# Lightning Q, o and the O projection of a core's own 64 tokens as (column half, token) on 128 partitions

## The chip, the cores and the metric

The kernel runs on one Trainium2 chip, as the same program on 8 cores that exchange nothing. Each core takes half of the 128 tokens of one of the four batch entries ("own" tokens, 64 of them) and reads its own copy of all weights. The metric is the time on the device in microseconds (us) of the slowest of the eight cores. Lower is better.

## The reference, cut to what matters

```python
x = x + cross_attention(layernorm(x), ctx_2048)       # one head of 1024, 2048 keys
x = x + lightning(layernorm(x))                       # below
x = x + ffn(layernorm(x))                             # ternary weights, int8 activations

def lightning(x):                                     # 16 heads of 64, causal, one chunk of 128
    q, k, v = x @ Wq, x @ Wk, x @ Wv
    q, k = rotary(q), rotary(k)
    o = ((q @ k.T) * decay) @ v                       # per head
    return rms_norm(o, rms_w) @ Wo

def ffn(x):
    h = silu(bit(x, w_gate)) * bit(x, w_up)
    return bit(rms_norm(h, ln_weight), w_down)
# bit(): activations quantized to 8 bits by their row's largest value,
#        weights to -1, 0, 1 by the mean of their absolute values over the whole matrix
```

K and V of the lightning attention are needed for all 128 tokens of the batch entry. Q, o, the O projection, the residual after it and the feed-forward block are needed for the own 64 tokens alone.

## The kernel before, in words

**Stages.** In order: cross attention over 2048 keys (to about 166 us), layer norm and transpose of x, the lightning attention (about 174 to 257 us), the O projection with the residual and the third layer norm (257 to 290 us), gate and up products (290 to 309 us), down product with rounding of its weights (309 to 339 us).

**Loads.** SyncE issues all weight loads from one list written out by `dma_order` (the constants `LOADS`, `GATE_BEFORE`, `UP_BEFORE`, `DOWN_BEFORE`). Two kinds stand in it. A projection weight unit (`ring<-wl`, L359, 512 KB: 128 rows of a 1024 by 1024 matrix) goes into a ring slot. In the lightning stage the ring has four slots, so each unit's load waits until TensorE has used the unit four places ahead (`unit_used`). A feed-forward tile (`ffn_raw<-wf`, L380, 1 MB) waits for its room. In this text LK0 to LK7, LQ0 to LQ7, LV0 to LV7 and WO0 to WO7 are the eight units of each lightning matrix, and D0 to D15 are the tiles of w_down. The list runs: LK, LQ and LV units with the last tiles of w_up between them, then LV1 to LV7, WO0 to WO3, D0 to D5, WO4 to WO7, D6 to D15. The queue is one list in order: a load that waits holds up all behind it. D12 and D13 also wait for the end of the O projection, D14 and D15 for gate products.

**The lightning attention on TensorE.** `transpose_tokens(1)` (L891), then the own rows of x are copied into PSUM by matmuls with a 64-column piece of the identity (L1000), twice, to both halves of the partitions. `project` (L902) makes K, Q and V: for each of 8 units, two matmuls with 128 columns of weights and 512 moving columns in fp32; each is recorded as two passes, so a unit is four records. Q is computed for all 128 tokens, though 64 of them are used. `transpose_features` (L908) transposes the rotated K. After LV0 comes `mean_weight(1)` (L962), a matmul that waits for VectorE's sum over w_up (`mean_sum`, L615). Then the rest of V, the transposes of Q (L1014), scores (L1024), the products with V (L1033, each head twice, for both halves of the partitions), transposes of o (L1041) and the O projection (L902 again, from `oT`).

**VectorE beside it.** It copies half of the transposed K (L783), rotates Q on 64 partitions by 1024 columns (`rotate`, L767 to L775), sums w_up's absolute means (L615) and from then on rounds w_up tiles (L644, L648) with ScalarE (L456).

**After the O projection.** PSUM banks 0 and 1 hold 128 by 1024, both halves of the partitions alike. VectorE scales and adds the residual (L811), takes the statistics (`layer_stats`, L653, L655), GpSimd makes the reciprocal root (L423, L425), VectorE subtracts the mean (L815), finds the largest value (L816), and quantizes the upper columns (L822, L823) while ScalarE does the lower ones (L557). TensorE meanwhile spreads the weight of the later norm over the partitions in four fp32 matmuls (L1050), and ScalarE copies them out (L552). TensorE transposes the quantized tokens (L1057), and gate and up products follow (L1068). They already run as pairs of 64-column matmuls.

**The end.** Absolute sums of D tiles are spread over ScalarE (L445) and VectorE (L605). The sum over w_down (`mean_sum(2)`, L615) needs the last of them, D15, which VectorE takes. Its result scales the rounding of w_down, which with the down product fills the time to the end.

Of the kernel before, what the change touches and what calls it, by code (L numbers as in the profile page):

```python
# [18 lines left out]
P = 128  # L25
# [11 lines left out]
NH = 16  # L37
# [89 lines left out]
def build(nc, x_in, mask, ctx, wx, bqk, bv, wl, wf, lnw_in, rmsw, rot_cos, rot_sin, decay, ident_in, swap_in, out):  # L127
    es = ExitStack()
    with es:
# [38 lines left out]
        otok = at("otok", 164, [P, E], F32)  # L168
        asb = at("asb", 160, [P, 2, 512], F32)
        xd = at("xd", 168, [P, E], F32)  # L170
        rot2 = at("rot2", 172, [P, E], F32)
        oT = at("oT", 172, [P, EB, P], F32)
# [5 lines left out]
        xn3 = at("xn3", 160, [P, E], F32)  # L178
        hw = at("hw", 160, [P, IH], F32)
        xq16 = at("xq16", 172, [P, E], I16)  # L180
        xqb = at("xqb", 174, [P, E], BF16)
# [20 lines left out]
        cosT = small("cosT", [P, HD])  # L202
        sinT = small("sinT", [P, HD])
        bias = small("bias", [P, 2 * EB])
        wrms = small("wrms", [P, EB])
        mhalf = small("mhalf", [P, 1])
        stats = small("stats", [P, 2, 6])
        mv = small("mv", [P, 2])
        vpe = small("vpe", [P, 1])
# [7 lines left out]
        ssq = small("ssq", [P, 1])  # L217
# [6 lines left out]
        isx = small("isx", [P, 1])  # L224
        scg = small("scg", [P, 1])
        scu = small("scu", [P, 1])
# [3 lines left out]
        hsum = small("hsum", [P, 1])  # L230
        hsc = small("hsc", [P, 1])
        yscale = small("yscale", [P, 1])
# [26 lines left out]
        ssq_ready = sem("ssq_ready")  # L259
        rstd_ready = sem("rstd_ready")  # L260
# [38 lines left out]
        xd_act, xd_dve = sem("xd_act"), sem("xd_dve")  # L299
# [9 lines left out]
        xd_kept = sem("xd_kept")  # L309
        xq16_done = sem("xq16_done")  # L310
# [33 lines left out]
        def _(sp):  # L344
# [9 lines left out]
            for kind, n in ORDER:  # L354
# [38 lines left out]
                if (kind, n) == ("a", UC[8]):  # L393
                    sp.dma_start(cosT[:], rot_cos).then_inc(rot_landed, 16)
                    sp.dma_start(sinT[:], rot_sin).then_inc(rot_landed, 16)
# [4 lines left out]
            for h in range(2):  # L400
                sp.dma_start(out[:, 512 * h:512 * h + 512],
                             xd[OWN * h:OWN * h + OWN, 0:512]).then_inc(out_landed, 16)
# [4 lines left out]
        def _(pool):  # L407
# [3 lines left out]
            for n, (v, scale, eps) in enumerate([(mv[:, 1:2], 1.0, 1e-5), (mv[:, 1:2], 1.0, 1e-5),  # L411
                                                 (ssq[:], 1.0 / E, 1e-5), (mv[:, 1:2], 1.0, 1e-5),
                                                 (hsum[:], 1.0 / I, 1e-6)]):
                if n == 2:

                    pool.wait_ge(ssq_ready, 1)
# [11 lines left out]
        def _(act):  # L428
# [89 lines left out]
            nc.scalar.copy(xd[:, 0:512], ps[:, 6, :]).then_inc(xd_act, 1)  # L518
# [9 lines left out]
            nc.scalar.copy(lqT[:].rearrange("p c t -> p (c t)"), ps[:, 4, :]).then_inc(lqT_done, 1)  # L528
# [4 lines left out]
            nc.scalar.copy(otok[:, 0:512], ps[:, 6, :]).then_inc(o_act, 1)  # L533
# [353 lines left out]
        def _(pe):  # L887
# [151 lines left out]
            for c in range(EB):  # L1039
                o = (c % 4) * P  # L1040
                ins = nc.tensor.transpose(ps[:, 4 - c // 4, o:o + P], otok[:, c * P:(c + 1) * P], ident[:])  # L1041
                if c % 4 == 3:
                    ins.then_inc(to_done, 1)
# [137 lines left out]
```

## Time and profile before

| what | us |
|---|---|
| median of 3 runs (lowest, highest) | 339.09 (338.40, 343.19) |
| profiled execution, span from the first to the last instruction on its slowest core (the only time shown of it) | 338.7 |
| spans of its eight cores | 328.4 to 338.7 |
| TensorE busy on that core | 265.2 (78%) |
| ScalarE busy | 171.8 (51%) |
| VectorE busy | 161.1 (48%) |
| GpSimd busy | 5.6 (2%) |
| data moved by DMA | 90.85 MB, mean 268 GB/s |

A span leaves out what lies before the first and behind the last instruction; the median stands 0.4 us above this one. Busy time alone does not say what bounds the kernel: its stages have different limits, so the views by stretch of time are the ones to read. PEclk in them is the granted TensorE clock as a share of full speed, 1.00 being 2.4 GHz and 0.50 being 1.2 GHz. DMA share is the mean busy share of the core's 16 DMA engines.

### The profile page before, as it was taken

The numbers are of one execution on the slowest core, as the hardware profiler recorded it, in microseconds if no ns is written. First come the engines' busy times: TensorE is split into PE (matmuls) and PEld (weight loads), VectorE is DVE, ScalarE is ACT, GpSimd is POOL, SyncE is SP. The second block draws the span as 40 slices with busy tenths as digits, with TensorE's granted clock in tenths as the row PEclk, the third lists the DMA queues.
The fourth block names the chain that finished last, engine by engine and source line by source line (L and its number), as shares of the span: only waits on it lengthen the run. The fifth ranks groups of instructions, "written<-read, shape, count | busy, mean of one in ns | idle before, by whom it ended". The sixth has DMA issues, their size and how long they took to land.

```text
span 338.7 us, 2478 instructions; the slowest of 8 cores (328.4 to 338.7 us)
## 1 busy us (share of the span) xinstructions
PE 265.2 (78%) x880; PEld 127.0 (37%) x880; DVE 161.1 (48%) x212; ACT 171.8 (51%) x180; POOL 5.6 (2%) x16
## 2 busy tenths in 40 slices
PE   0898895999959999998669776678887497793554
PEld 0644443544434455443224222234373142351311
DVE  2202111154203647877910030048958917688895
ACT  1202064171515358954009994227599114888893
POOL 1000000000000000000000000000000001001000
PEclk9999986688868888888757779987977967699598
DMA  7969999999999855899997999983899999980001
GB/s 190 337 191 227 358 341 341 272 341 363 300 332 275 310 183 189 235 309 327 319 368 240 313 327 343 331 304 121 265 302 317 335 350 355 353 332 0 0 2 31
DMA packets 19196, 90.85 MB, mean 268 GB/s; under 512 B 2664, under 2 KB 2920, under 8 KB 13040
## 3 DMA queue, kind: packets, MB, share of 16 engines
q1 hardware_dynamic: 19024, 90.13, 81.0%
q10 hardware_dynamic: 160, 0.56, 0.5%
q8 instruction: 7, 0.11, 0.1%
q14 instruction: 5, 0.04, 0.0%
HBM read 90.42 MB, written 0.26 MB: 268 GB/s over the span
## 4 chain that ended last, share of the span: by engine, by line
PE 54%; DMA 23%; DVE 13%; issue 4%; ACT 3%; POOLq 0%; POOL 0%; SPq 0%; ACTq 0%; DVEq 0%
PE ps L902 25%; DMA ring<-wl 13%; DMA ring<-ctx 10%; PE ps L930 10%; PE ps L952 9%; PE ps L908 5%; DVE tern L648 3%; DVE w L644 2%; ACT junk L445 2%; PE ps L1050 1%; PE ps L891 1%; PE ps L1000 1%; PE ps L1024 1%; DVE absacc L605 1%; DVE hid L836 1%
## 5 line engine op out<-in xcount | busy, mean ns | idle before, releaser
L902 PE MATMUL ps<-ring,xT 128*128 128x512 f32 x192 | 102.5, 691 | 10.8 <-DMA ring<-wl 10.8
L445 ACT ACTIVATE junk<-ffn_raw 128x2048 fp8e4<-128x2048 f32 x37 | 70.7, 1910 | 33.2 <-DMA ffn_raw<-wf 31.5
L902 PEld LDWEIGHTS ps<-ring,xT 128*128 128x128 f32 x192 | 41.1, 220 | 69.3 <-issue 50.1
L456 ACT ACTIVATE w<-ffn_raw,wscale 128x2048 int16<-128x2048 f32 x33 | 63.7, 1996 | 4.7 <-DVE wscale L622 4.7
L648 DVE TENSOR_SCALAR tern<-w 128x2048 fp8e4<-128x2048 int16 (+1 forms) x48 | 48.5, 1045 | 4.7 <-ACT w L456 4.0
L952 PE MATMUL ps<-ring,pT 128*128 128x512 f32 x60 | 35.8, 736 | 1.5 <-DVE pT L722 1.5
L908 PE MATMUL ps<-ident,ring 128*128 128x128 f32 x120 | 21.2, 336 | 19.8 <-DMA ring<-ctx 17.9
L930 PE MATMUL ps<-keysT,qT 128*128 128x512 f32 x64 | 33.3, 681 | 0.9 <-DVE keysT L677 0.9
L468 ACT COPY keysT<-ps 128x512 f32<-128x512 f32 x15 | 8.8, 586 | 40.4 <-PE ps L908 40.4
L908 PEld LDWEIGHTS ps<-ident,ring 128*128 128x128 f32 x120 | 17.9, 174 | 27.5 <-issue 14.8
L677 DVE COPY keysT<-ps 128x512 f32<-128x512 f32 x15 | 10.3, 690 | 33.1 <-PE ps L908 33.1
L605 DVE TENSOR_REDUCE absacc<-ffn_raw 128x1 f32<-128x2048 f32 x11 | 24.8, 2279 | 2.6 <-DMA ffn_raw<-wf 2.5
L902 PE MATMUL ps<-ring,oT 128*128 128x512 f32 x32 | 18.9, 758 | 6.7 <-DMA ring<-wl 5.4
L930 PEld LDWEIGHTS ps<-keysT,qT 128*128 128x128 f32 x64 | 13.7, 216 | 19.1 <-issue 19.1
L644 DVE TENSOR_SCALAR w<-ffn_raw,wscale 128x2048 int16<-128x2048 f32 x14 | 17.9, 1280 | 0.0
L952 PEld LDWEIGHTS ps<-ring,pT 128*128 128x128 f32 x60 | 12.9, 236 | 12.9 <-issue 11.0
L1068 PE MATMUL ps<-tern,xqT 128*64 128x512 fp8e4 x128 | 15.9, 415 | 0.7 <-ACT xqT L559 0.7
L1097 PE MATMUL ps<-tern,hqT 128*64 128x512 bf16 x64 | 11.7, 491 | 5.0 <-DVE tern L648 4.1
L902 PEld LDWEIGHTS ps<-ring,oT 128*128 128x128 f32 x32 | 7.7, 248 | 17.3 <-issue 9.6
L767 DVE TENSOR_TENSOR rot<-ps,cosT 128x1024 f32<-128x1024 f32 (+1 forms) x2 | 2.4, 1215 | 21.8 <-PE ps L902 21.8
L495 ACT ACTIVATE sc<-sc,negmax 128x512 f32<-128x512 f32 x4 | 2.9, 718 | 16.0 <-DVE negmax L707 16.0
L1068 PEld LDWEIGHTS ps<-tern,xqT 128*64 128x64 bf16 x128 | 7.7, 120 | 8.5 <-issue 2.2
(133 smaller groups left out, 159.7 us busy)
## 6 DMA issues: line engine op xcount, KB each, us to landing
ffn_raw<-wf SPq DMA_DIRECT2D x48, 1024.0 KB, 14.2
ring<-wl SPq DMA_DIRECT2D x32, 512.0 KB, 9.2
ring<-wx SPq DMA_DIRECT2D x24, 512.0 KB, 10.5
ring<-ctx SPq DMA_DIRECT2D x15, 512.0 KB, 8.3
sc<-mask SPq DMA_DIRECT2D x4, 256.0 KB, 11.5
x<-x_in SPq DMA_DIRECT2D x1, 512.0 KB, 3.9
vnew<-bv SPq DMA_DIRECT2D x1, 512.0 KB, 5.5
asb<-decay ACTq DMA_DIRECT2D x1, 512.0 KB, 4.1
```

Of the source, the lines that this page charges most:

```text
L445: nc.scalar.activation(junk[:], raw[f][:], ACT.Abs, accum_out=absacc[:, f:f + 1], saturate=False).then_inc(abs_act, 1)
L456: nc.scalar.activation(w16[r], raw[r][:].rearrange("p (h c) -> p h c", h=2), ACT.Copy, scale=wscale[:, m:m + 1]).then_inc(round_act, 1)
L605: nc.vector.tensor_reduce(absacc[:, f:f + 1], raw[f][:], AX.X, ALU.add, apply_absolute_value=True).then_inc(abs_dve, 1)
L644: link(nc.vector.tensor_scalar(w16[r], raw[r][:].rearrange("p (h c) -> p h c", h=2), scale, 1.0, ALU.mult, ALU.min))
L648: nc.vector.tensor_scalar(tern[r][:, :, :], w16[r], -1.0, 1.0, ALU.max, ALU.min, **clamp).then_inc(ternary, 1)
L677: ins = nc.vector.tensor_copy(keysT[:, 4:8, cols], ps[:, b + 1, :].rearrange("p (c t) -> p c t", c=4))
L902: ins = nc.tensor.matmul(ps[:, b + h, :], lhs[:, c, :], ring[SLOT[units[c]]][:, 512 * h:512 * h + 512], start=(c == 0), stop=(c == EB - 1))
L908: ins = nc.tensor.transpose(ps[:, b + c // 4, (c % 4) * P:(c % 4 + 1) * P], src[:, c * P:(c + 1) * P], ident[:])
L930: ins = nc.tensor.matmul(ps[:, 6, :], qT[:, c, :], keysT[:, c, :], start=(c == 0), stop=(c == EB - 1))
L952: ins = nc.tensor.matmul(ps[:, 2 + h, :], pT[:, c, :], values[:, 512 * h:512 * h + 512], start=(c == 0), stop=(c == BT - 1))
L1068: ins = nc.tensor.matmul(ps[OWN * t:OWN * t + OWN, b + ic, :], xqT[:, c, :], tern[f][:, c % 2, 512 * t:512 * t + 512], start=(c == 0), sto ...
L1097: ins = nc.tensor.matmul(ps[OWN * h:OWN * h + OWN, 2, :], hqT[:, j, OWN * t:OWN * t + OWN], tern[f][:, ib % 2, 512 * h:512 * h + 512], sta ...
```

## The change

Everything that belongs to the own 64 tokens from Q on is laid out as 128 partitions: partition 64 h + t holds column half h (512 columns) of token t. A matmul with 64 columns of tokens writes one half of the partitions, so a unit's two column halves go to the two halves of the partitions, as a pair of 64-column matmuls (`project_halves`), in place of two matmuls with 128 columns.

- Own rows of x: two matmuls in place of four, one copy out in place of two.
- Q and O projection by `project_halves`. The number of matmuls stays.
- Rotation of Q on 128 partitions by 512 columns. Its tables and those for K come as one tensor of 128 KB by one load, where two loads of 32 KB were.
- Each head's product with V once (16 matmuls in place of 32). Transposes of Q and o: 4 each in place of 8 each.
- o's copies, its square sum, the residual, statistics, subtraction, largest value and quantization work on 512 columns in place of 1024. ScalarE no longer quantizes half, nor copies the residual.
- Three row sums must now be joined over the two halves of the partitions: `across` multiplies by a swap matrix, for the square sum of o (before the O projection), for the statistics (behind it) and for the largest value. The last one stands in TensorE's order behind the four spreading matmuls.

```diff
+            def project_halves(units, b, chunks, lhs):
+                for c in chunks:
+                    wait_unit(pe, units[c])
+                    for h in range(2):
+                        ins = nc.tensor.matmul(ps[OWN * h:OWN * h + OWN, b, :], lhs[:, c, 0:OWN],
+                                               ring[SLOT[units[c]]][:, 512 * h:512 * h + 512],
+                                               start=(c == 0), stop=(c == EB - 1))
+                    ins.then_inc(unit_used, 1)
+            def across(src, b, n, done):
+                nc.tensor.matmul(ps[:, b, 0:n], swap[:], src, start=True, stop=True).then_inc(done, 1)
...
             for h in range(2):
-                for t in range(2):
-                    ins = nc.tensor.matmul(ps[OWN * t:OWN * t + OWN, 6 + h, :], ident[:, 0:OWN], x[:, 512 * h:512 * h + 512],
-                                           start=True, stop=True)
+                ins = nc.tensor.matmul(ps[OWN * h:OWN * h + OWN, 6, :], ident[:, 0:OWN], x[:, 512 * h:512 * h + 512],
+                                       start=True, stop=True)
             ins.then_inc(own_done, 1)
             project(range(ULK, ULK + EB), 0, range(EB), xT)
-            project(range(ULQ, ULQ + EB), 2, range(EB), xT)
+            project_halves(range(ULQ, ULQ + EB), 2, range(EB), xT)
...
-            for c in range(EB):
-                ins = nc.tensor.transpose(ps[:, 4, c * OWN:(c + 1) * OWN], rot2[0:OWN, c * P:(c + 1) * P], ident[0:OWN, 0:OWN])
+            for j in range(4):
+                ins = nc.tensor.transpose(ps[:, 4, j * P:(j + 1) * P], rot2[:, j * P:(j + 1) * P], ident[:])
...
+            pe.wait_ge(ident_landed, 32)
+            pe.wait_ge(ssq_ready, 1)
+            across(ssq[:], 7, 1, xswap_done)
             pe.wait_ge(oT_act, 1)
             pe.wait_ge(oT_dve, 1)
-            project(range(UWO, UWO + EB), 0, range(EB), oT)
+            project_halves(range(UWO, UWO + EB), 0, range(EB), oT)
+            pe.wait_ge(xstats_ready, 1)
+            across(stats[:, 0, :], 3, 6, xswap_done)
             pe.wait_ge(lnw_landed, 16)
             for ic in range(IC):
...
+            pe.wait_ge(xmax_ready, 1)
+            across(amax[:, 0:1], 3, 1, xswap_done)
...
-            rotate(rot2, 2, OWN).then_inc(qrot_done, 1)
+            rotate(rot2, ps[:, 2, :], 2, NH // 2).then_inc(qrot_done, 1)
...
-            link(nc.vector.scalar_tensor_tensor(xd[:], pair(0), rstd[:, 2:3], xd[:], ALU.mult, ALU.add))
-            layer_stats(xd)
+            dve.wait_ge(xd_act, 1)
+            link(nc.vector.scalar_tensor_tensor(xd[:], ps[:, 0, :], rstd[:, 2:3], xd[:], ALU.mult, ALU.add))
+            nc.vector.bn_stats(stats[:, 0, :], xd[:]).then_inc(xstats_ready, 1)
+            dve.wait_ge(xswap_done, 2)
+            link(nc.vector.tensor_copy(stats[:, 1, :], ps[:, 3, 0:6]))
+            nc.vector.bn_aggr(mv[:], stats[:].rearrange("p h s -> p (h s)")).then_inc(var_ready, 1)
...
-            link(nc.vector.tensor_reduce(amax[:, 0:1], xn3[:], AX.X, ALU.max, apply_absolute_value=True))
+            nc.vector.tensor_reduce(amax[:, 0:1], xn3[:], AX.X, ALU.max, apply_absolute_value=True).then_inc(xmax_ready, 1)
+            dve.wait_ge(xmax_ready, 1)
+            dve.wait_ge(xswap_done, 3)
+            link(nc.vector.tensor_tensor(amax[:, 0:1], amax[:, 0:1], ps[:, 3, 0:1], ALU.max))
...
-            link(nc.vector.tensor_scalar(xq16[:, 512:E], xn3[:, 512:E], s127[:, 0:1], 127.0, ALU.mult, ALU.min))
-            nc.vector.tensor_scalar(xqb[:, 512:E], xq16[:, 512:E], -128.0, 127.0, ALU.max, ALU.min).then_inc(xq_done, 1)
-            dve.wait_ge(xq16_done, 1)
-            nc.vector.tensor_scalar(xqb[:, 0:512], xq16[:, 0:512], -128.0, 127.0, ALU.max, ALU.min).then_inc(xq_done, 1)
+            link(nc.vector.tensor_scalar(xq16[:], xn3[:], s127[:, 0:1], 127.0, ALU.mult, ALU.min))
+            nc.vector.tensor_scalar(xqb[:], xq16[:], -128.0, 127.0, ALU.max, ALU.min).then_inc(xq_done, 1)
```

The list of loads, its order and the ring are not touched, nor what happens from the gate products on, but for a copy of the residual on ScalarE that falls away.

## Rows read from the trace of the kernel before

**Rows 1.** View by core: span, mean granted clock.

```profile
core 5: 338.7 us, clock 0.822
core 7: 338.7 us, clock 0.800
```

**Rows 2.** Busy time by stretch, core 5; last three columns: PEclk, DMA share, GB/s.

```profile
178.00:184.00 6.00, 6.00 (x12) 2.51 (x13) 0.52 (x1) 5.82 (x6) 0.00 (x0) 0.78 0.68 212
184.00:224.00 40.00, 30.05 (x54) 11.18 (x53) 3.64 (x4) 25.42 (x27) 0.00 (x0) 0.83 0.99 330
224.00:240.00 16.00, 13.29 (x35) 6.00 (x33) 13.40 (x16) 11.27 (x9) 0.00 (x0) 0.89 0.56 177
254.00:292.00 38.00, 26.14 (x64) 10.94 (x64) 25.50 (x32) 17.29 (x25) 2.03 (x4) 0.77 0.99 338
```

**Rows 3.** SyncE's issues of LQ7, LV0 and D15, each with its time to landing.

```profile
212.25 0.33 SPq L359 DMA_DIRECT2D ring<-wl  x1
...
DMA to landing us min/median/max: 7.8/7.8/7.8
...
214.93 0.33 SPq L359 DMA_DIRECT2D ring<-wl  x1
...
DMA to landing us min/median/max: 9.4/9.4/9.4
...
298.08 0.33 SPq L380 DMA_DIRECT2D ffn_raw<-wf  x1
...
DMA to landing us min/median/max: 6.4/6.4/6.4
```

**Rows 4.** Timeline of VectorE, core 5, the end of the sums.

```profile
306.25 2.28 DVE L605 TENSOR_REDUCE absacc<-ffn_raw 128x1 f32<-128x2048 f32 x1
...
308.63 0.17 DVE L615 TENSOR_REDUCE tot<-absacc 128x1 f32<-128x16 f32 x1
```

**Rows 5.** Chain that ended last, core 5, 170 to 340 us: start, length, what.

```profile
218.83 5.40 PE ps L902 x8
229.91 5.25 PE ps L902 x8
...
244.88 0.65 PE ps L1014 x8
...
257.25 3.59 PE ps L902 x4
260.87 10.50 DMA ring<-wl
...
271.41 10.19 PE ps L902 x16
281.60 4.31 PE ps L1050 x8
```

**Rows 6.** Timeline of TensorE, core 5: own rows into PSUM.

```profile
174.12 3.68 PE L1000 MATMUL ps<-x,ident 128*64 128x512 f32 x8 [0.87 <-DVE xT L663]
```

**Rows 7.** Busy time by stretch, core 5, at 1.2 GHz (columns as Rows 2).

```profile
170.80:177.60 6.80, 5.45 (x16) 2.42 (x16) 1.11 (x2) 0.59 (x1) 0.00 (x0) 0.50 1.03 372
...
257.00:260.50 3.50, 3.25 (x4) 1.51 (x5) 3.50 (x4) 3.50 (x3) 0.00 (x0) 0.52 0.89 307
```

**Rows 8.** Timeline of VectorE, core 5: rotation of Q, first of its operations, and w_up's sum.

```profile
225.74 1.21 DVE L767 TENSOR_TENSOR rot<-ps,cosT 64x1024 f32<-64x1024 f32 x1
...
229.32 0.15 DVE L615 TENSOR_REDUCE tot<-absacc 128x1 f32<-128x16 f32 x1
```

**Rows 9.** Timelines of VectorE and TensorE, core 5: last quantized columns; a swap matmul.

```profile
289.07 0.29 DVE L825 TENSOR_SCALAR xqb<-xq 128x512 bf16<-128x512 int16 x1 [1.04 <-ACT xq L557]
...
311.46 0.35 PE L1082 MATMUL ps<-hst,swap 128*128 128x2 f32 x2 [2.23 <-DVE hst L854]
```

**Rows 10.** Busy time by stretch, core 5, then core 4 (columns as Rows 2).

```profile
295.00:303.00 8.00, 8.00 (x78) 4.13 (x74) 5.33 (x6) 7.79 (x12) 0.00 (x0) 1.00 0.99 411
...
295.00:300.00 5.00, 0.60 (x3) 0.54 (x3) 4.63 (x9) 3.56 (x5) 0.00 (x0) 0.69 0.00 0
```

More of the change, by code:

```diff
@@ L229, in build @@
         hst = small("hst", [P, 2])
-        hsum = small("hsum", [P, 1])
-        hsc = small("hsc", [P, 1])
-        yscale = small("yscale", [P, 1])
+        scalars = small("scalars", [P, 10])
+        mhalf, vpe, ssq, ssum, isx, scg, scu, hsum, hsc, yscale = (scalars[:, n:n + 1] for n in range(10))
         assert base + at_small[0] <= nc.sbuf_usable_end, (base + at_small[0], nc.sbuf_usable_end)
@@ L540, in _ @@
             act.wait_ge(wrms_landed, 16)
-            for c in range(4):
-                ins = nc.scalar.activation(oT[:, c, :], ps[:, 4, c * P:(c + 1) * P], ACT.Copy, scale=wrms[:, c:c + 1])
+            for j in range(2):
+                for h in range(2):
+                    c = 4 * h + j
+                    ins = nc.scalar.activation(oT[:, c, :], ps[:, 4, j * P + h * OWN:j * P + h * OWN + OWN], ACT.Copy, scale=wrms[:, c:c + 1])
             ins.then_inc(oT_act, 1)
             act.wait_ge(to_done, 2)
+            act.wait_ge(ssq_ready, 1)
             act.dma_start(lnw[:], lnw_in).then_inc(lnw_landed, 16)
@@ L798, in _ @@
             dve.wait_ge(o_done, 1)
-            nc.vector.tensor_copy(otok[:, 512:E], ps[:, 7, :]).then_inc(o_dve, 1)
+            nc.vector.tensor_copy(otok[:, 256:512], ps[:, 7, 0:256]).then_inc(o_dve, 1)
             dve.wait_ge(to_done, 2)
             dve.wait_ge(wrms_landed, 16)
-            for c in range(4, EB):
-                ins = nc.vector.tensor_scalar(oT[:, c, :], ps[:, 3, (c - 4) * P:(c - 3) * P], wrms[:, c:c + 1], None, ALU.mult)
+            for j in range(2, 4):
+                for h in range(2):
+                    c = 4 * h + j
+                    ins = nc.vector.tensor_scalar(oT[:, c, :], ps[:, 3, (j - 2) * P + h * OWN:(j - 2) * P + h * OWN + OWN],
+                                                  wrms[:, c:c + 1], None, ALU.mult)
             ins.then_inc(oT_dve, 1)
+            dve.wait_ge(ssq_ready, 1)
+            dve.wait_ge(xswap_done, 1)
+            nc.vector.tensor_tensor(ssum[:], ssq[:], ps[:, 7, 0:1], ALU.add).then_inc(ssum_ready, 1)
             make_ternary(TERNARY["output"])
@@ L1029, in _ @@
             pe.wait_ge(v_dve, 1)
-            for h in range(NH):
+            for g in range(NH // 2):
                 for t in range(2):
-                    ins = nc.tensor.matmul(ps[OWN * t:OWN * t + OWN, 6 + h // 8, (h % 8) * HD:(h % 8 + 1) * HD],
+                    h = g + t * (NH // 2)
+                    ins = nc.tensor.matmul(ps[OWN * t:OWN * t + OWN, 6 + g // 4, (g % 4) * HD:(g % 4 + 1) * HD],
                                            asb[:, h % 2, (h // 2) * OWN:(h // 2 + 1) * OWN], vtok[:, h * HD:(h + 1) * HD],
@@ L1161 @@
         b, half = divmod(core, 2)
-        order, rot_cos, rot_sin, decay = _constants(half)
+        order, rot, decay = _constants(half)
         old = ctx[b, :KO, :]
```

109 lines of the change are left out of this document (48 added, 61 removed).

## The prediction, as it was made before the changed kernel was run

> **What bounds the kernel now.** I read the view by core first: cores 5 and 7 end last, at the same span [rows 1]. The steps are worked out on core 5. Next the busy time by stretch: behind the cross attention the DMA share is 0.99 from 184 to 224 us and again from 254 to 292 [rows 2]. No engine is close to that, so loading of weights sets the pace. Between, two stretches have room: 178 to 184 at 0.68 (32% of 6 us, 1.9 us unused) and 224 to 240 at 0.56 (44% of 16 us, 7 us unused) [rows 2]. What a faster TensorE can win is that room.
>
> Then the end. D15, the last tile, is issued at 298.08 and lands 6.4 us later, at 304.4 [rows 3]. VectorE starts its absolute sum at 306.25, 1.8 us late, because it has other work, and the sum over w_down follows at 308.63 [rows 4]. From there to the end are 30.1 us of rounding and down products that the change leaves as they are. So the time is: landing of D15, plus up to 1.8 us until VectorE takes it, plus 2.4 us, plus 30.1 us.
>
> Last the chain of waits, for what holds the loads up [rows 5]. A unit's load waits for a ring slot. Before 240 us the slots are held by TensorE: Q's last two units take it 5.40 us from 218.83, then V waits for the rotation of Q and the sum over w_up behind it, and goes on only at 229.91. In the O projection the order is turned about: WO4 is issued at 260.87 and lands at 271.4, behind D0 to D5, and only then four units take 10.19 us, to 281.6.
>
> **The change, part by part.** All prices are from the one profiled execution of 338.7 us; the median is 0.4 us above it, which I add at the end.
>
> *Do the halves run side by side?* The own rows are the only fp32 matmuls with 64 weight columns and 512 moving ones: 8 passes in 3.68 us [rows 6], at a clock of 0.50 [rows 7]. At 0.52 WO0's unit of four 128-column passes takes 3.59 us [rows 5, 7], 0.9 a pass, so eight in a row would be 7.2. Two passes of the own rows therefore share one slot of 0.92 us, and a pair of 64-column matmuls costs two slots, 1.84 us at 0.50 and half of it, 0.9, at 1.00. A unit of Q or of the O projection then costs 1.84 or 0.9 in place of 3.6 or 1.8. The own rows' pair moves the same operand through both halves; the new pairs move different ones, which these rows don't show (a rival below).
>
> *Own rows.* Two pairs become one: 1.84 us less on TensorE, before LK0. This hands slots to the loads earlier in the stretch with 1.9 us unused. As LK0 then falls more into the clock of 0.50, I count 1.4 us, between 0 (the loads don't profit) and 1.84. From 184 to 224 the loads are saturated and carry these 1.4 us through: LQ7 lands at 212.25 + 7.8 - 1.4 = 218.6, LV0 at 214.93 + 9.4 - 1.4 = 222.9 [rows 3].
>
> *Q.* LQ6 is waited for until 218.83 [rows 5], so lands at 217.4 now; two units at 1.84 end at 221.1, where 224.22 was: 3.1 earlier, of which 1.4 is told above. At full clock it would be LQ7's landing plus 0.9, 219.5. I take the slow clock, since TensorE has now more idle time.
>
> *From Q's end to V.* K's transposes and copy stay: from Q's end to the first step of the rotation, at 225.74 [rows 8], 1.5 us, some 0.9 more if the transposes meet half clock. The rotation of Q takes 3.6 us, from 225.74 to the sum at 229.32 [rows 8]; on half the columns of twice the partitions, 1.8 and some fixed cost, 2.0. So VectorE reaches the sum over w_up at 229.3 - 3.1 - 1.6 = 224.6, or 225.5 then. TensorE itself must do LV0 first: landing at 222.9, plus 2.6 (two units of V take 5.25 [rows 5]; 1.7 to 3.5 by the clock), 225.5, and the small matmul of the mean with its wait, 0.5. V goes on at about 226.0, where 229.91 was: 3.9 earlier, with 2.9 to 4.8 as bounds. The seven units behind it and their loads are unchanged, so WO0 to WO3 and D0, D1 and on are issued 3.9 us sooner. The rounding that D4 waits for starts from the same sum, so it moves along.
>
> *Scores to the O projection.* Half the products with V, half the copies, one swap more that waits for the square sum (behind it on TensorE is only WO0, whose operand ScalarE finishes after that sum): about 1 to 2 us less. It brings nothing of its own: the units WO4 to WO7 lie behind D0 to D5 in the one list and land when the stream brings them, 3.9 earlier.
>
> *O projection.* WO4 lands at 271.4 - 3.9 = 267.5, WO5 to WO7 (1.57 MB at 338 GB/s) 4.6 later. Four units at 1.84 end at 274.9 at the latest (281.6 before); at full clock WO7 is waited for and the end is 273.
>
> *Residual to quantized tokens: the new wait.* Before, from 281.6 to 289.4, 7.8 us [rows 9], 1.0 of it waiting for ScalarE's half. Now a VectorE step on 512 columns is 0.6 to 0.7 (1.21 for 1024 [rows 8]): residual and statistics 1.35, a swap 0.55 (0.35 for the matmul [rows 9] and its two hand-overs), copy and aggregate 0.5, subtraction and largest value 1.2: 3.6 us. But the swap of the largest value is queued behind four spreading matmuls, 4.31 us [rows 5], that can't start before the swap of the statistics at 1.9. So it runs at 6.2 at the earliest, and at 8.7 when the clock is 0.50 (eight passes of 0.85 to 0.9). Behind it on TensorE wait the transposes of the tokens and all gate products. With 0.55 for the swap and 1.6 for scale and quantization: 8.4 to 10.9 us in place of 7.8. This step becomes slower. It is covered while the O projection ends 6.7 earlier: the tokens are ready at 285.8 at the latest, 3.6 before the old time, about as far ahead as the stream. Without that cover it would cost 0.6 to 3.1.
>
> *Table load, 64 KB more:* 0.2 us at 330 GB/s, in a stretch far ahead; that its rows are longer goes against it. I take 0.
>
> **Sum.** D15's issue no longer waits for gate products, and the stream from 240 on is unbroken but no faster: D15 lands 3.9 earlier, less 0.3 because neighbours' streams move with it, so 3.6. Of the 1.8 us before VectorE takes it I count 0.6 for the slowest of eight cores, as only a core whose VectorE came late has it. 338.7 - 3.6 - 0.6 = 334.5, and 0.4 for the median: 334.9 us.
>
> **A rule against it.** Core 5 moves 338 GB/s while all cores load [rows 2], and 411 from 295 to 303, when core 4 moves none [rows 10]. Cores that load together thus seem to limit each other. The Trainium skill, HBM Reference, section Specifications (TRN2), says that two cores share one memory domain of some 716 GB/s, 358 for each when both stream, and that a core alone gets about 425. The trace agrees with 338 and 411. By the rule, room that both cores of a pair use at last could be paid back as a lower rate, which is the second rival; its price is worked out there from rows.
>
> **The rivals.**
>
> *1. The room closes further.* If the clock is 1.00 from Q's end on: LV0 takes 1.7 (0.9 less), V's next unit 1.7 in place of 3.5 (1.8 less; the two take 5.25 [rows 5]), the own rows give their full 1.84 (0.4 more), and D15's wait of 1.8 goes whole (1.2 more). 334.9 - 4.3 = 330.6. For it: 7 us are unused. Against it: the stretches at half clock are ones in which TensorE had just waited (0.87 us before the own rows [rows 6], and before WO0 for o's copies), and waiting grows.
>
> *2. Memory gives no more.* The stream goes on at the pace of all cores together; D15 lands 1 earlier and VectorE's 0.6 is won: 338.7 - 1.6 + 0.4 = 337.5. For it: 338 against 411. Against it: from 224 to 240 core 5 had 177 GB/s and a share of 0.56 [rows 2], so it asked for little, and was not held back.
>
> *3. The halves don't run side by side with different moving operands.* Then Q and the O projection cost as before. The own rows' 1.4 and the rotation's 1.6 stay; the longer residual step takes 0.6 back: 338.7 - 2.4 + 0.4 = 336.7. Gate and down products, in pairs already, speak against it.
>
> *4. Slower: TensorE stays at 1.2 GHz through V.* With less to do it may not rise. V's seven units, from 229.91 to 244.88 [rows 5], take 15.0; at 3.5 each they would take 24.5: 9.5 more, against 4.2 won: 338.7 + 5.3 + 0.4 = 344.4. It decides from the third additional slow unit on (1.8 each). Against it: V's units are what they were, and the second of them already ran at full clock (two in 5.25, one slow [rows 5]).
>
> **How the numbers follow.** Forecast 0.50, rival 1 0.23, rival 2 0.18, rival 3 0.04, rival 4 0.05. Two per cent, about what a measurement of this kernel can tell from no change, is 6.8 us: faster means below 332.3. Rival 1 lies there in four of five cases (0.18), the forecast in one of eight (0.06): faster 0.24. Slower is rival 4 with most units slow: 0.04. The rest, 0.72, is within 2%. The range takes in rival 1's middle and rivals 2 and 3, and the bounds of the V step: 330.0 to 339.0.
>
> **What would show it.** In the new profile: the own rows at 1.9 us; a Q unit at 0.9 to 1.9; V going on 3 to 5 us sooner after K; the DMA share of the stretch behind K's transposes above 0.56 or that stretch shorter; D15 landing near 301 on the slowest core; the swap of the largest value starting right behind the last spreading matmul, several us after the largest value itself; 30 us from the sum over w_down to the end. Wrong would be: D15 where it was, although V came sooner (rival 2); pairs at 3.6 or 1.8 (rival 3); or gate products that start later than the stream allows, so that the new wait sets the end.

## The result, and the profile after

The changed kernel takes 337.58 us (median of 18 runs, 335.56 to 339.13) where the kernel before takes 341.36 in 18 runs made beside them (338.40 to 343.44). The ratio is 0.9894 with a 95% interval of 0.9868 to 0.992: 1.1% faster, 3.6 us (2.7 to 4.5). The forecast was 334.9 after 339.09, a ratio of 0.9876 and 4.2 us. The absolute number is low mostly because the three runs shown of before stand 2.3 us under the median of the 18.

The view by core, changed kernel (span, mean granted clock), shows core 7 alone as the last one; core 5, its equal before [rows 1], is 1.6 us ahead of it.

```profile
core 5: 333.9 us, clock 0.789
...
core 7: 335.5 us, clock 0.763
```

Timeline of TensorE, changed kernel, core 5, from the own rows to V:

```profile
176.20 1.98 PE L1006 MATMUL ps<-x,ident 128*64 128x512 f32 x4 [0.88 <-DVE xT L649]
...
210.75 1.08 PE L904 MATMUL ps<-ring,xT 128*64 128x512 f32 x4 [2.08 <-DMA ring<-wl]
...
218.77 1.97 PE L904 MATMUL ps<-ring,xT 128*64 128x512 f32 x4 [2.09 <-DMA ring<-wl]
221.06 1.97 PE L904 MATMUL ps<-ring,xT 128*64 128x512 f32 x4 [0.32 <-DMA ring<-wl]
222.97 1.97 PE L915 MATMUL ps<-ident,rot 128*128 128x128 f32 x8
224.86 2.25 PE L895 MATMUL ps<-ring,xT 128*128 128x512 f32 x4
227.78 0.38 PE L969 MATMUL ps<-tot,ones 128*128 128x1 f32 x2 [0.67 <-DVE tot L601]
```

The own rows take 1.98 us in place of 3.68 [rows 6]. A unit of Q takes 1.97 at the low clock and 1.08 in the shortest row, where two took 5.40 [rows 5]. The halves do run side by side. The last two units each wait for their load, by 2.09 and 0.32 us: here the stream is late, not TensorE.

This execution reached the own rows 2.08 us later than the one before (176.20 against 174.12). As the mean of the eight cores they start at 172.0 before and at 172.6 in this execution; whether the one table load, which lies ahead of them and was counted as 0, has a part in that is not shown. So stages are counted from the start of the own rows from here on. On core 5, Q ends at 223.03 - 176.20 = 46.8, where it was 224.22 - 174.12 = 50.1. V goes on at 228.16 - 176.20 = 52.0 (the chain of core 5 below), where it was 229.91 - 174.12 = 55.8: 3.8 earlier, forecast 3.9.

Timeline of VectorE, changed kernel, core 5, the rotation of Q and the sum over w_up:

```profile
225.58 0.68 DVE L750 TENSOR_TENSOR rot<-ps,rot 128x512 f32<-128x512 f32 x1
...
227.56 0.16 DVE L601 TENSOR_REDUCE tot<-absacc 128x1 f32<-128x16 f32 x1
```

From the rotation's first step to the sum are 1.98 us, where they were 3.58 [rows 8]; forecast 2.0.

Busy time by stretch, changed kernel, core 5 (columns as in rows 2; the stretches lie 2 us later, with the own rows):

```profile
180.00:186.00 6.00, 6.00 (x12) 2.63 (x11) 0.00 (x0) 5.73 (x7) 0.00 (x0) 0.76 0.81 249
186.00:226.00 40.00, 27.58 (x62) 8.39 (x61) 4.67 (x6) 25.47 (x27) 0.00 (x0) 0.71 0.99 345
226.00:242.00 16.00, 14.46 (x37) 5.99 (x35) 14.50 (x18) 11.50 (x7) 0.00 (x0) 1.00 0.75 219
256.00:294.00 38.00, 24.55 (x98) 8.94 (x96) 22.69 (x28) 17.08 (x20) 1.74 (x3) 0.68 1.00 352
```

Against [rows 2], both stretches with room have filled up in part: the first from a DMA share of 0.68 to 0.81, the one at V from 0.56 to 0.75 (177 to 219 GB/s). The two full stretches are as full as before, and on this core they move no less (345 and 352 GB/s, where it was 330 and 338).

One core can mislead, so this table has the mean over the eight cores, in us behind the start of the own rows of each core. It is worked out from the traces, one execution each: before, the changed kernel, and the changed kernel twice more (c1 and c2 below, on two different chips). The mean's matmul is `mean_weight(1)`; the first unit of V behind it follows within 0.3 us.

```
                                     before   after     c1     c2
LQ7 lands                             44.8    43.9    44.8   44.4
transposes of K start (Q has ended)   47.6    46.0    46.7   46.5
LV0 lands                             49.6    48.5    49.3   49.1
mean's matmul after LV0 (V goes on)   53.2    50.7    51.5   51.8
transposes of Q start (V has ended)   67.2    63.6    65.0   65.4
WO4 lands                             93.6    90.4    92.0   93.1
O projection ends                    102.5    96.6    98.3   99.0
transposes of the tokens start       110.3   106.6   109.2  108.6
D15 lands                            128.1   125.3   127.1  128.2
sum over w_down                      131.2   128.0   130.0  130.8
end                                  161.6   158.3   160.3  161.1

DMA idle from LK3's landing to D15's   9.0     5.8     6.3    6.3
GB/s while busy, WO0 to D0 landing     328     316     306    298
```

Three executions of one kernel differ by 2.8 us at the end, as much as the change is worth. So the table is read for what all three share: V goes on earlier by 1.4 to 2.4, V has ended earlier by 1.8 to 3.6, DMA engines idle 2.7 to 3.2 us less. D15 is earlier by 2.8, 1.0 and not at all.

Then the end, on the slowest core, 7. First TensorE from the last four O units on, changed kernel:

```profile
267.06 6.69 PE L904 MATMUL ps<-ring,oT 128*64 128x512 f32 x16 [8.96 <-DMA ring<-wl]
...
275.33 0.43 PE L911 MATMUL ps<-stats,swap 128*128 128x6 f32 x2 [1.58 <-DVE stats L802]
275.69 6.77 PE L1060 MATMUL ps<-lnw 8*128 8x512 f32 x8
282.40 0.58 PE L911 MATMUL ps<-amax,swap 128*128 128x1 f32 x2
...
284.88 0.58 PE L1069 MATMUL ps<-identb,xqb 128*128 128x128 bf16 x4 [1.90 <-DVE xqb L819]
```

VectorE beside it, and at the end of the sums:

```profile
276.76 0.69 DVE L809 TENSOR_REDUCE amax<-xn 128x1 f32<-128x512 f32 x1
...
283.09 0.15 DVE L812 TENSOR_TENSOR amax<-amax,ps 128x1 f32<-128x1 f32 x1 [5.64 <-PE ps L911]
...
302.58 2.27 DVE L591 TENSOR_REDUCE absacc<-ffn_raw 128x1 f32<-128x2048 f32 x1
...
305.26 0.17 DVE L601 TENSOR_REDUCE tot<-absacc 128x1 f32<-128x16 f32 x1 [0.41 <-ACT junk L432]
```

And two stretches of it by busy time (columns as in rows 2):

```profile
267.00:273.80 6.80, 6.69 (x16) 1.55 (x16) 0.00 (x0) 0.17 (x2) 0.00 (x0) 0.54 1.00 355
275.70:282.40 6.70, 6.70 (x10) 2.26 (x9) 1.54 (x4) 1.76 (x3) 1.03 (x2) 0.53 1.01 346
```

The new wait is there as forecast. The largest value is known at 277.45, its swap starts at 282.40, right behind the spreading matmuls, and VectorE sits 5.64 us for it. From the end of the O projection at 273.75 to the quantized tokens at 284.74 (the last step starts at 284.44 in the chain below) are 11.0 us, where core 5 took 7.8 before [rows 5, 9]. Granted clock in both stretches is 0.53 to 0.54: TensorE, which had just waited 8.96 us for WO4, went through both at 1.2 GHz, and the spreading takes 6.77 us where it took 4.31 [rows 5].

From the sum at 305.26 to the end of the span, 335.5, are 30.2 us, 30.1 before.

What the end hangs on is in the chains of waits (start, length, what). The slowest core, 7:

```profile
267.06 6.72 PE ps L904 x16
...
275.77 6.70 PE ps L1060 x8
282.47 0.53 PE ps L911 x2
...
284.44 0.30 DVE xqb L819
...
286.14 16.41 PE ps L1079 x111
...
303.24 2.00 ACT junk L432 x2
305.35 0.74 DVE hid L830
```

And core 5, on which the forecast was worked out, with its going on at V:

```profile
227.56 0.17 DVE tot L601
...
228.16 3.56 PE ps L895 x8
...
267.60 1.97 PE ps L904 x4
269.58 4.61 PE ps L904 x12
274.21 0.33 SPq L368
274.58 21.28 DMA ffn_raw<-wf
295.88 2.01 ACT junk L432 x2
```

On core 5 the chain goes through tiles of w_down that wait their turn in the stream. On core 7 it goes through the new wait and the gate products behind it; D15, landed at 302.0 (issued at 294.2, 7.8 to landing), is summed 3.3 us later. So on the core that ends last the cover of the new wait is used up. What it costs is a question for the experiments.

### The profile page after: what moved, and what is told of

It is laid out like the page before. It is cut to its first block, busy times and chain, and to the rows that moved or that the text cites. A ratio compares the mean times of both kernels' runs of the same rounds, so it can differ in the third digit from the quotient of the medians.

```text
span 335.5 us, 2393 instructions; the slowest of 8 cores (325.0 to 335.5 us)
## 1 busy us (share of the span) xinstructions
PE 260.1 (78%) x838; PEld 120.4 (36%) x838; DVE 156.2 (47%) x212; ACT 170.1 (51%) x178; POOL 7.9 (2%) x16
## 4 chain that ended last, share of the span: by engine, by line
PE 59%; DMA 25%; DVE 10%; issue 2%; ACT 1%; POOLq 0%; POOL 0%; SPq 0%; ACTq 0%; DVEq 0%
PE ps L895 20%; DMA ring<-wl 14%; DMA ring<-ctx 10%; PE ps L937 10%; PE ps L959 9%; PE ps L915 5%; PE ps L1079 5%; PE ps L904 4%; DVE tern L634 3%; DVE w L630 2%; PE ps L1060 2%; PE ps L1029 1%; PE ps L884 1%; PE ps L1107 1%; ACT junk L432 1%
## 5 line engine op out<-in xcount | busy, mean ns | idle before, releaser
L895 PE MATMUL ps<-ring,xT 128*128 128x512 f32 x160 | 85.1, 692 | 5.4 <-DMA ring<-wl 5.3
L895 PEld LDWEIGHTS ps<-ring,xT 128*128 128x128 f32 x160 | 34.4, 220 | 52.5 <-issue 43.0
L959 PE MATMUL ps<-ring,pT 128*128 128x512 f32 x60 | 37.6, 767 | 1.5 <-DVE pT L708 1.5
L904 PE MATMUL ps<-ring,oT 128*64 128x512 f32 x32 | 12.5, 953 | 9.7 <-DMA ring<-wl 9.0
L1079 PE MATMUL ps<-tern,xqT 128*64 128x512 fp8e4 x128 | 18.5, 464 | 0.7 <-ACT xqT L548 0.7
L904 PE MATMUL ps<-ring,xT 128*64 128x512 f32 x32 | 12.3, 900 | 8.4 <-DMA ring<-wl 8.4
L1107 PE MATMUL ps<-tern,hqT 128*64 128x512 bf16 x64 | 12.7, 543 | 4.1 <-DVE tern L634 3.3
L750 DVE TENSOR_TENSOR rot<-ps,rot 128x1024 f32<-128x1024 f32 (+1 forms) x2 | 1.9, 950 | 25.8 <-PE ps L895 25.8
L1079 PEld LDWEIGHTS ps<-tern,xqT 128*64 128x64 bf16 x128 | 8.5, 132 | 10.4 <-issue 2.2
```

What stands on the lines that cost most here:

```text
L895: ins = nc.tensor.matmul(ps[:, b + h, :], lhs[:, c, :], ring[SLOT[units[c]]][:, 512 * h:512 * h + 512], start=(c == 0), stop=(c == EB - 1))
L904: ins = nc.tensor.matmul(ps[OWN * h:OWN * h + OWN, b, :], lhs[:, c, 0:OWN], ring[SLOT[units[c]]][:, 512 * h:512 * h + 512], start=(c == 0) ...
L959: ins = nc.tensor.matmul(ps[:, 2 + h, :], pT[:, c, :], values[:, 512 * h:512 * h + 512], start=(c == 0), stop=(c == BT - 1))
L1079: ins = nc.tensor.matmul(ps[OWN * t:OWN * t + OWN, b + ic, :], xqT[:, c, :], tern[f][:, c % 2, 512 * t:512 * t + 512], start=(c == 0), sto ...
L1107: ins = nc.tensor.matmul(ps[OWN * h:OWN * h + OWN, 2, :], hqT[:, j, OWN * t:OWN * t + OWN], tern[f][:, ib % 2, 512 * h:512 * h + 512], sta ...
```

## The experiments

Two readings compete. By the forecast the stream sets the end, and what TensorE gives back counts as far as it takes idle time out of the stream. By the other, the new wait has taken the stream's place. Each run has its ratio to the kernel before on the same chip, with its 95% interval; a difference between two kernels that ran side by side is that of their ratios, times the median of before.

### The change again, and its halves

Run c1 is the changed kernel once more.

> The changed kernel itself, for comparison with the three beside it on one chip. All theories: about 0.989 of the kernel before.

0.9916 (0.9883 to 0.9948), 336.84 us against 340.66. It repeats within the intervals.

Run e1 puts the part of Q alone into the kernel before: pairs, rotation and transposes of Q. Own rows twice and the O projection stay.

```diff
-            project(range(ULQ, ULQ + EB), 2, range(EB), xT)
+            project_halves(range(ULQ, ULQ + EB), 2, range(EB), xT)
...
-            rotate(rot2, 2, OWN).then_inc(qrot_done, 1)
+            rotate(rot2, ps[:, 2, :], 2, NH // 2).then_inc(qrot_done, 1)
```

> The kernel before with the Q part alone: Q projection as pairs of 64-column matmuls, rotation and transposes of Q on 128 partitions; own rows, o, O projection and residual as before. Theory A (the win is that V starts sooner and the load stream, which sets the end, runs ahead): V goes on about 2 us sooner and the time is 1.5 to 2.5 us less, ratio 0.993 to 0.996. Rival B (the win comes from the faster O projection, or from the shorter residual): no change, ratio 0.999 to 1.001.

0.9961 (0.9921 to 1.0), 338.81 us.

Run e2 is its complement: the changed kernel with Q as it was.

```diff
-            project_halves(range(ULQ, ULQ + EB), 2, range(EB), xT)
+            project(range(ULQ, ULQ + EB), 2, range(EB), xT)
...
-            rotate(rot2, ps[:, 2, :], 2, NH // 2).then_inc(qrot_done, 1)
+            rotate(rot2, pair(2, OWN), 2, NH, OWN).then_inc(qrot_done, 1)
```

> The changed kernel with the Q part undone: Q projection with 128 columns, rotation on 64 partitions. Theory A: what is left is the own rows' 0.9 us and the earlier O projection, which takes off up to 1 us of lateness at D15's sum; ratio 0.994 to 0.998, some 2 us slower than the changed kernel. Rival B: as the changed kernel, 0.989 to 0.991.

0.996 (0.992 to 1.0), 340.24 us. Each half is worth 1.3 to 1.4 us (0.39% and 0.40% of 340.66), and together 2.7, where the whole change gave 2.9 beside them. That fits parts that add up, with Q's part no larger than the rest; but both intervals reach 1.0, so with ±1.4 us neither half alone is shown to be faster, and no finer split is possible. The O projection's halves alone were not tried, since the layout of the residual hangs on them.

### Is the new wait the bound?

Run e4 does the spreading between WO3 and WO4, in time in which TensorE waits for loads anyway. The two swaps then follow the O projection with nothing between.

```diff
-            project_halves(range(UWO, UWO + EB), 0, range(EB), oT)
-            pe.wait_ge(xstats_ready, 1)
-            across(stats[:, 0, :], 3, 6, xswap_done)
+            project_halves(range(UWO, UWO + EB), 0, range(4), oT)
+            pe.wait_ge(ssum_ready, 1)
             pe.wait_ge(lnw_landed, 16)
             for ic in range(IC):
...
+            project_halves(range(UWO, UWO + EB), 0, range(4, EB), oT)
+            pe.wait_ge(xstats_ready, 1)
+            across(stats[:, 0, :], 3, 6, xswap_done)
```

> The changed kernel with the four spreading matmuls moved between WO3 and WO4, where TensorE waits 9 us for a load, so that the swap of the largest value is no longer queued behind them. All theories: the swap runs within 1 us of the largest value and gate products start 2 to 5 us sooner. Theory A: D15's landing sets the end, so 0 to 1 us less than the changed kernel, ratio 0.986 to 0.989. Rival C (the new wait sets the end): 2 to 4 us less, ratio 0.978 to 0.984.

0.9876 (0.9828 to 0.9925), 335.47 us. On another chip the same kernel ran beside the changed one again (c2), as run e11:

> The changed kernel again, beside the three others. 0.989 to 0.992 of the kernel before.

> The changed kernel with the spreading matmuls between WO3 and WO4, again. 1 to 1.5 us less than the changed kernel: 0.985 to 0.989 of the kernel before. If the first run's difference was chance: as the changed kernel.

c2 gave 0.9928 (0.9897 to 0.996), e11 0.9916 (0.9885 to 0.9947). Timeline of TensorE in e4, core 0:

```profile
254.42 5.90 PE L904 MATMUL ps<-ring,oT 128*64 128x512 f32 x16 [0.69 <-ACT oT L532]
260.26 3.69 PE L1058 MATMUL ps<-lnw 8*128 8x512 f32 x8
...
269.08 4.55 PE L904 MATMUL ps<-ring,oT 128*64 128x512 f32 x12 [5.12 <-DMA ring<-wl]
274.04 1.08 PE L904 MATMUL ps<-ring,oT 128*64 128x512 f32 x4 [0.42 <-DMA ring<-wl]
276.71 0.39 PE L911 MATMUL ps<-stats,swap 128*128 128x6 f32 x2 [1.58 <-DVE stats L802]
278.83 0.38 PE L911 MATMUL ps<-amax,swap 128*128 128x1 f32 x2 [1.74 <-DVE amax L809]
281.12 0.58 PE L1071 MATMUL ps<-identb,xqb 128*128 128x128 bf16 x4 [1.90 <-DVE xqb L819]
```

The swap of the largest value now follows it at once, and from the end of the O projection (275.12) to the transposes of the tokens are 6.0 us, where core 7 of the changed kernel took 11.1 (273.75 to 284.88). As means over the cores it is 6.2 us in e4 and in e11, where c1 and c2 took 10.9 and 9.6, and 7.7 before. The wait is gone, and the time moved by 1.4 us on one chip and 0.4 on the other, each less than its interval is wide. So the new wait by itself costs the end about a microsecond; with these intervals two are possible. The chain that ended last in e11, core 2, says what is left:

```profile
258.86 12.99 DMA ring<-wl
271.90 6.13 PE ps L904 x16
278.04 0.33 SPq L368
278.42 23.11 DMA ffn_raw<-wf
```

It is the stream, through WO4's landing and the tiles of w_down behind it. The chains of all cores say how near the two paths lie. Before the change, the chain runs through the spreading matmuls and on to the sum over w_down, with no load of w_down behind them, on two of the eight cores. In the changed kernel it runs so on two, three and two (this execution, c1 and c2), core 7 above among them, and in e4 and e11 on none. As a kernel that computes all, e4 beats the kernel before on both chips; that it beats the changed kernel is not shown.

### Delay the loads again

Run e5 does the own rows' pair four times over: three more pairs ahead of LK0.

```diff
-            for h in range(2):
-                ins = nc.tensor.matmul(ps[OWN * h:OWN * h + OWN, 6, :], ident[:, 0:OWN], x[:, 512 * h:512 * h + 512],
-                                       start=True, stop=True)
+            for b in (7, 6, 7, 6):
+                for h in range(2):
+                    ins = nc.tensor.matmul(ps[OWN * h:OWN * h + OWN, b, :], ident[:, 0:OWN], x[:, 512 * h:512 * h + 512],
+                                           start=True, stop=True)
```

> The changed kernel with the own rows made four times (8 matmuls of 64 columns in place of 2), so that K starts three pairs, 5.5 us, later. Theory A (what TensorE does before K sets when ring slots come free, and the load stream has no room to take a delay up): D15 lands 4.5 to 5.5 us later than in the changed kernel and the time is 4 to 5.5 us longer, ratio to the kernel before 1.003 to 1.008. Rival B (the loads between K and V take a shift up): less than 2 us, ratio below 0.998.

0.9997 (0.9946 to 1.0047), 342.72 us against 343.73. By the trace LK0 starts 5.64 us behind the first of the own rows, as the mean over the cores, where it was 1.92 in the next run on that chip (e6): 3.7 us of delay, 1.24 for each pair added, between the 1.97 and the 1.08 of such pairs above. Against the changed kernel's 0.9894 and 0.9928 the time rose by 3.5 or 2.4 us; but those are from other chips, and the changed kernel itself did not run on this one. The interval lies across both expectations, 1.003 to 1.008 and below 0.998. The traces of this chip, one execution each, show less: counted from the own rows, as means over the cores, LQ7 lands 1.6 us later than in e6 and in e7, LV0 1.3 and 2.0, D0 1.5 and 1.3. LK3 lands 3.5 to 4.5 us behind the own rows in e6 and e7, where it is 0.7 to 1.1 in the executions of the table. That TensorE, waiting for those loads anyway, takes up a part of the delay would explain it. So a part of the delay does reach the loads (1.3 to 1.5 of 3.7 us at D0); that it comes back nearly whole at the end is not shown.

### Take load off the stream

Run e6 loads half of D6, D11 and D14, 1.5 MB less; the other half of each tile is not computed from its own weights but from a repetition of the first. Run e7 does so with the early spreading of e4.

```diff
-                    sp.dma_start(raw[n][:], wf[n]).then_inc(ffn_landed[n % NG], 16)
+                    sp.dma_start(raw[n][:], wf[n][:, 0:1024] if n in HALF else wf[n]).then_inc(ffn_landed[n % NG], 16)
```

> The changed kernel with three tiles of w_down, D6, D11 and D14, loaded by half (their other half is left out and the first is used twice; 1.5 MB or 4.6 us of stream less, engine work the same). Stream alone sets the end: 4 to 4.6 us less than the changed kernel, ratio 0.977 to 0.981. Theory A with the new wait as the next bound: D15 lands 4 us earlier, but the gate and up products behind the swap of the largest value end no earlier, so 0.5 to 2 us less, ratio 0.985 to 0.990.

> The same half loads of D6, D11 and D14 with the spreading matmuls moved between WO3 and WO4. Theory A with the new wait as the next bound: that bound is gone, so nearly all of the 4.6 us comes through, 3 to 4.6 us less than with the move alone, ratio 0.974 to 0.979. Rival (something else, as ScalarE's sums or the rounding, is the next bound): 0 to 1.5 us less, ratio 0.983 to 0.988.

e6 gave 0.9867 (0.9821 to 0.9912), e7 0.9855 (0.978 to 0.993). Neither tells the theories apart, since the half loads were hardly shorter. In e7 a half tile landed 2.5, 3.1 and 2.4 us after its predecessor (means over the cores, from the trace), a whole one (D8 after D7) 3.0. The first 4 KB of every 8 KB row took nearly as long as all 8 KB. The edit did not do what it says.

So the loads were made again from one piece: the first half of each tile's bytes.

```diff
-                    sp.dma_start(raw[n][:], wf[n]).then_inc(ffn_landed[n % NG], 16)
+                    sp.dma_start(raw[n][:], wf[n].rearrange("p (h c) -> (p h) c", h=2)[0:P, :] if n in HALF else wf[n]).then_inc(ffn_landed[n % NG], 16)
```

> As the run with less to load, but the 512 KB of D6, D11 and D14 are one contiguous piece of memory in place of every other 4 KB, since the halves took as long to land as whole tiles. If contiguous halves take half the time, D15 lands 4 us earlier against WO7. Stream alone sets the end: 4 to 4.6 us less than the changed kernel. Theory A with the new wait as the next bound: 0.5 to 2 us less. Rival (a tile's landing time hangs on its number of rows, not its bytes): D15 lands no earlier, no change.

> The contiguous half loads with the spreading matmuls between WO3 and WO4. Theory A with the new wait as the next bound: 3 to 4.6 us less than with the move alone. Rival (another bound stands right behind the stream): 0 to 1.5 us less.

Now a half tile lands 1.4, 1.8 and 1.6 us after its predecessor in e10 and a whole one 3.2. e9 gave 0.9875 (0.9838 to 0.9913), 1.8 us less than c2 beside it (0.9928). e10 gave 0.9847 (0.981 to 0.9883), 2.4 us less than e11 (0.9916). Three half tiles then take 4.8 us in place of 9.7. So a shorter stream does make the kernel faster, with and without the new wait, but of its 4.9 us about half or less comes back. What comes due then in e9 is the new wait, as its chain on core 3 shows:

```profile
274.35 0.43 PE ps L918 x2
274.78 6.03 PE ps L1067 x8
...
284.49 17.08 PE ps L1086 x112
...
302.26 2.00 ACT junk L439 x2
```

The swap of the statistics, the spreading, then the gate and up products, and ScalarE's last sum behind them: no load stands in it. On seven of eight cores of e9 the chain runs through the spreading with no load of w_down behind it, in e10 on none. D15, whose issue waits for a gate product, lands 4.8 us behind D14 in e9 and 2.7 in e10, as means over the cores; and the sum over w_down stands 4.5 us behind D15's landing on cores 0 to 3 of e9, where c2 has 2.7 there. Early spreading let 1.0 us more through in the time (0.9875 to 0.9847), within the intervals. So the stream is one bound, and the new wait with the gate products stands right behind it. In e10 the sum still stands 3.8 us behind D15's landing, where e11 has 2.8, and VectorE takes D15 1.4 us behind its landing in place of 0.4; another order of its work was not tried.

### Take TensorE's half of V away

Run e8 leaves out the upper 512 columns of V, so TensorE has half as much to do from LV0 on, while all loads stay.

```diff
-                    for h in range(2):
+                    for h in range(1 if units[0] == ULV else 2):
```

> The changed kernel with the upper 512 columns of V left out: V's eight units cost TensorE half, some 7 us less. Rival D (TensorE's time in V goes straight to the end): 5 to 7 us less than the changed kernel, ratio 0.972 to 0.977. Theory A (only the room that the load stream still has can be won, 1.8 us between LV3 and WO0 and 0.6 behind it): 1 to 2.5 us less, ratio 0.984 to 0.989.

0.9831 (0.9735 to 0.9928), 339.12 us against 343.73, with an interval that reaches over both expectations. Timeline of TensorE in e8, core 7:

```profile
225.41 2.07 PE L895 MATMUL ps<-ring,xT 128*128 128x512 f32 x2 [2.46 <-DMA ring<-wl]
...
234.40 1.12 PE L895 MATMUL ps<-ring,xT 128*128 128x512 f32 x2 [1.15 <-DMA ring<-wl]
237.51 3.38 PE L895 MATMUL ps<-ring,xT 128*128 128x512 f32 x4 [1.99 <-DMA ring<-wl]
```

TensorE now waits for V's units behind LV0, by 1.15 and 1.99 us here and 2.9 as the mean over the cores, where it is 0.2 to 0.3 in the changed kernel; so it has stopped being what holds them. From V's going on to the transposes of Q it took 12.2 us (mean over the cores), where e6, the changed kernel up to there, took 12.9 on the same chip: half of the matmuls gone, 0.7 us shorter. Idle time of the DMA engines from LK3's to D15's landing is 4.4 us, in e6 5.6. So by the traces there is little room left at V, about one microsecond. By the ratios of the changed kernel on other chips (0.9894 to 0.9928) the run would be 2.2 to 3.3 us faster, more than that room; with an interval of ±3.3 us the time does not decide it.

## Why the prediction was right in size, and where its terms were off

**What bounds it.** Right in the main, and too simple. A shorter stream (e9, e10) moves the end, and taking the new wait away (e4, e11) hardly does. But the forecast let the stream alone set the end, and the path through the O projection, the spreading and the gate products ends close beside it: it is the chain on two or three of eight cores, before and after, and on seven in e9.

**Halves side by side.** Right: 1.97 us for a pair of four records at a granted clock of 0.50, which is 1.2 GHz, where the forecast had 1.84, with different moving operands. Rival 3 falls.

**Own rows.** 1.4 us was to reach LQ7 and LV0. On core 5 it was about that (LQ7's landing 1.1 earlier, LV0's 1.6, counted from the own rows). Over eight cores it is 0.9 and 1.1, and 0 to 0.5 in c1 and c2. This term was too large: LK0 starts 1.6 us earlier in all three executions (1.9 behind the own rows in place of 3.5), and less than that reaches LQ7.

**Q to V.** On core 5 the sizes came out: Q's end 3.3 earlier (3.1), rotation 1.6 less (1.6), V on 3.8 earlier (3.9). What V waited for last was not LV0 on TensorE, by which the 3.9 was worked out, but VectorE's sum (the 0.67 us before the mean's matmul), as K's transposes took 1.97 us at the low clock, which the forecast had named as possible. As the mean of eight cores V goes on 2.4, 1.7 and 1.4 earlier. The step that failed is working it out on one core. Cores 5 and 7, level as the slowest before, were late at just this place: 2.2 and 2.4 us behind the mean core at V's going on. On core 5, 1.2 of that came between LQ7's landing and the start of K's transposes, which took 4.0 us there and 2.8 on the mean core. The change gave these two cores 3.8 and 4.5 us at V, and the mean core less.

**V itself.** Counted as unchanged; it became 0.4 to 1.1 us shorter (14.0 to 12.9, 13.6 and 13.6). TensorE waits for V's loads no less than before (0.2 to 0.3 us on the mean core, 0.3 before); the granted clock over V, as a mean over the cores, was 0.92 and is 0.98, 0.94 and 0.93. A small piece of rival 1, not its 4.3 us.

**D15.** Forecast 3.6 earlier, with 0.3 lost to neighbours. It is 2.8 earlier in the execution beside before, and 1.0 and not at all in c1 and c2. From the end of V to D15's landing took 60.9 us before, and 61.7, 62.0 and 62.8 in the three executions after: 0.8 to 1.9 lost, not 0.3. A part of rival 2, a lower rate once all cores use their room, would look like this, but it is not shown. Between the landings of WO0 and D0 the stream moved 298 to 316 GB/s where it had 328; yet e4, e9, e10 and e11, the same kernel up to there, moved 326, 327, 310 and 321, so the fall is not clear of what executions differ by. From D0's landing to D11's, with all engines full, it is 341 before and 341, 340 and 336 after. c1 and c2 ran on two chips on which the kernel before was timed but not traced, and no run changed one core alone, so the cause of the loss stays open. The Trainium skill, HBM Reference, section Specifications (TRN2), gives each of two cores that stream from one memory domain about 358 GB/s. The 338 to 352 on core 5 while its stretch is full lie near that figure; the 372 of [rows 7], with core 4 at 322 in the same stretch of its own span, lies above it, so here it is not a ceiling of one core. One sentence of the forecast's sum was wrong as well: D15's issue still waits for gate products on every core (on core 5, D14's and D15's together 18.1 us, the longer 14.8). It cost nothing, as D15 lands 2.7 us behind D14, no more than the 2.9 to 3.4 between the tiles ahead of it; in e9 it did.

**D15's lateness.** Forecast 0.6 won. From D15's landing to the sum it was 3.1 on the mean core and is 2.7, 3.0 and 2.6: 0.1 to 0.5. On core 7 it went from 3.1 to 3.3: the sum waits there for ScalarE's last tile (the releaser in VectorE's row).

**The new wait.** Its size was forecast as 8.4 to 10.9 us, and 11.0 was measured on core 7, at the low clock. That it is covered was right but for the 1.4 and 0.4 us that e4 and e11 win; on the core that ends last the chain goes through it. The cover was thinner than forecast: the O projection was to end 6.7 earlier, and as the mean over the cores it ends 5.9, 4.2 and 3.5 earlier, and the transposes of the tokens start 3.7, 1.1 and 1.7 earlier.

**The tail.** 30.1 forecast, 30.2 measured.

**Rival 4.** V does not stay at 1.2 GHz: granted clock is 1.00 from 226 to 242 us on core 5. It decided elsewhere, and for less: the spreading behind the wait for WO4 stays at it on core 7.

In sum: V's lead was 1.5 to 2.5 us too large for the mean core, V's own time gave 0.4 to 1.1 back, and the stream lost 0.5 to 1.6 more than forecast. The total of 4.2 against a measured 3.6 (2.7 to 4.5) is nearer than the terms are. That is luck in part: errors of both signs stand in it, and the two cores that set the time before were the ones that won most at V. On the other two chips the change gave 2.9 and 2.5 us, about halfway between the forecast and the 1.6 of rival 2. Rival 2 as a whole falls with the interval of 0.9868 to 0.992, as it needs 0.9953, but the interval of c2 takes it in.

## What to carry to other kernels

In a kernel bound by its stream of loads, a faster engine is worth the idle time that it takes out of the stream, less what the stream loses again behind it (0.8 to 1.9 us here, from a cause that stays open); so look for stretches with a DMA share under one, and count no saving elsewhere. Work such a sum out on several cores: the slowest can be slow at just the place that the change repairs, as cores 5 and 7 were here, and the mean core then wins less. Before a small cross-partition step is put in behind a long matmul, see whether that matmul could run while TensorE waits for loads; here that took 3.4 us off the step (9.6 to 6.2), though little of it reached the end as long as the stream was the later path.

## What the runs showed that was not expected

- Half of a tile as the first 4 KB of every 8 KB row (512 KB) needed 2.4 to 3.1 us of the stream in e7, the whole 1 MB 3.0; the same 512 KB in one piece 1.4 to 1.8 in e10.
- The new wait, covered as long as the stream is longer, reaches back into the stream when that is cut: in e9 it holds D15's issue, and D15 lands 4.8 us behind D14 in place of 2.5 to 2.7.
- The four spreading matmuls, untouched by the change, became slower: 4.2 us before as a mean over the cores, 5.7, 6.5 and 5.2 in the three executions after. On core 7 they ran at 0.53, which is the 1.2 GHz level, behind a wait of 8.96 us for WO4 and four units at the same level. The mean clock over a whole execution says less: 0.81 before, 0.78 after, but 0.83 in e6, on a chip that neither c1 nor c2 ran on.
- Executions of one kernel differ by some 3 us in where the stream stands at the same stage, so single steps of a change of 1% have to be read over many cores, and its halves by ratios.
